# Moving a residual, two layer norms and a weight split around the hand-over from cross attention to a gated mixture

## What was changed

Four things move; no arithmetic is added or taken away.

- The norms of batches 0 and 1 for stage 3 go from steps 13 and 17 of stage 2 to steps 14 and 18 (`NORM3`), that is one step later.
- The norm of batch 2 goes from ahead of the first gates to behind their last part, ahead of `gates_out3(0)`. The residual of batch 3 goes behind the first gated product of the mixture, and its norm behind the second. The mixture's transposes and gates of the second half move by a step with it (`LN3`, `LOGITS3`, `GATES3`).
- The load of the mixture's weights is waited for before the two next loads are issued.
- The five split pieces go from steps 5, 7, 9, 11 and 13 of stage 2 to steps 3 to 7.

```diff
-        TURN_U, W3 = 5, [5, 7, 9, 11, 13]
+        TURN_U, W3 = 5, [3, 4, 5, 6, 7]
+        NORM3 = [14, 18]
...
-        LN3, LOGITS3, GATES3 = [0, 2], 4, 10
+        LN3, LOGITS3, GATES3 = [0, 3], 5, 11
...
             sp.dma_start(w2place[:, 0:n], packed["mixw"]).then_inc(load["mixw"], 16)
+            sp.wait_ge(load["mixw"], 16)
             for pk, (name, n) in LATER.items():
...
-                if i == 2:
+                if i == 3:
                     norms3(1)
...
-                    if due(i, TURN_N) is not None:
+                    if s == 4 and due(i, TURN_N) is not None:
                         ln_norm(s + 1, due(i, TURN_N))
-                        if s == 2 and due(i, TURN_N) == 1:
+                    if s == 2 and i in NORM3:
+                        ln_norm(3, NORM3.index(i))
+                        if i == NORM3[1]:
                             norms3(0)
                     if s == 2 and 0 <= i - UNITS - lag < 4:
                         logits3(0, i - UNITS - lag)
-                    if due(i, TURN_R) is not None:
+                    if due(i, TURN_R) is not None and (s == 4 or due(i, TURN_R) < 3):
                         residual(s, due(i, TURN_R))
...
             def mixture3():
                 logits3(0, 4)
+                ln_norm(3, 2)
                 gates_out3(0)
                 for i in range(UNITS3):
...
                     if i == 0:
+                        residual(2, 3)
+                    if i == 1:
+                        ln_norm(3, 3)
                         norms3(1)
```

## The program it belongs to

```python
# x: 4 batches x 256 tokens x 128 channels, ctx_1024: 4 x 64 x 128, all float32
x = x + tanh(g_xattn[0]) * _L0_xattn_ref(_layernorm(x), ctx_1024, ...)
x = x + tanh(g_ffn[0]) * _L0_ffn_ref(_layernorm(x), ...)
x = x + tanh(g_xattn[1]) * _L1_xattn_ref(_layernorm(x), ctx_1024, ...)   # stage 2
x = x + tanh(g_ffn[1]) * _L1_ffn_ref(_layernorm(x), ...)                 # stage 3
...

def _L1_ffn_ref(hidden_states, sim_matrix, gates, q_proj, k_proj, v_proj, o_proj):
    def _gating(hidden_states, sim_matrix, gates):
        logits = _normalize(flat, -1) @ _normalize(sim_matrix, 0) - sigmoid(gates)
        gated = relu(logits)
        ...                                    # at least 2 experts, then a softmax over the active ones
        return softmax(masked_logits, axis=-1)
    rw = _gating(hidden_states, sim_matrix, gates)
    q = einsum('bte,bted->btd', rw, einsum('btc,ecd->bted', hidden_states, q_proj))   # k, v alike
    attn = softmax(causal(q @ k.T * scale)) @ v
    return einsum('bted,edc->btc', attn[:, :, None, :] * rw[..., None], o_proj)
```

## Where the time went without the edit

| what | value |
|---|---|
| time, median of 3 runs | 525.89 us (523.25 to 526.28) |
| the profiled execution | 524.62 us, span 522.7 us |
| busy share of PE, DVE, ACT, POOL | 84%, 65%, 48%, 45% |
| 217 to 226 us, end of stage 2: PE busy, granted clock | 7.22 of 9 us, 0.81 |
| 226 to 236 us, first gates: PE busy, granted clock | 0.26 of 10 us, 0.56 |
| 226 to 236 us, first gates: DVE busy | 8.02 of 10 us |
| 236 to 244 us, first expert steps: PE busy, granted clock | 6.53 of 8 us, 0.50 |
| 262 to 300 us, later expert steps: PE busy, granted clock | 35.43 of 38 us, 1.00 |

### Profiler output for the unedited kernel

How to read it: one execution, slowest core, us unless ns; L and a number is a source line. 1 busy time by engine, 2 the same in 40 slices (tenths; PEclk the granted TensorE clock), 3 DMA queues, 4 the chain that set the end, 5 groups by cost and what they waited for, 6 DMA issues and landing times.

```text
span 522.7 us, 7124 instructions
## 1 busy us (share of the span) xinstructions
PE 437.0 (84%) x2386; PEld 330.0 (63%) x2386; DVE 338.5 (65%) x870; ACT 248.8 (48%) x528; POOL 235.9 (45%) x206
## 2 busy tenths in 40 slices
PE   4777998889899889628798986978887999888897
PEld 3656886568688445416586665944454598646696
DVE  5687464858894478674853849777755600699943
ACT  1575766556576468402234332025553377144441
POOL 1345987967778433214575565044420000234520
PEclk9797999999999989866999999889997899899889
DMA  8500000000000470000000000030000000000001
GB/s 350 236 1 0 2 1 2 0 0 2 0 2 0 165 321 1 1 0 2 1 1 1 0 1 0 2 112 0 1 3 0 0 1 2 0 2 0 1 1 40
DMA packets 2195, 16.39 MB, mean 31 GB/s; under 512 B 368, under 2 KB 1008, under 8 KB 1264
## 3 DMA queue, kind: packets, MB, share of 16 engines
q1 hardware_dynamic: 2160, 15.94, 7.7%
HBM read 15.42 MB, written 0.52 MB: 30 GB/s over the span
## 4 chain that ended last, share of the span: by engine, by line
PE 41%; POOL 22%; DVE 21%; issue 11%; ACT 3%; DMA 1%; POOLq 0%; DVEq 0%; ACTq 0%
POOL rounded_scores L448 8%; PE banks L828 5%; POOL pair L448 4%; POOL rounded_probsT L448 4%; PE banks L835 2%; PE banks L976 2%; PE banks L977 2%; PE banks L978 2%; DVE smax L1891 2%; DVE ln_h L1605 2%; PE banks L1034 2%; PE banks L1085 2%; PE banks L1093 2%; DVE ln_stats L1589 2%; POOL ln_rstd L396 1%
## 5 line engine op out<-in xcount | busy, mean ns | idle before, releaser
L396 POOL TENSOR_TENSOR ln_rstd<-ln_var_eps,half_neg 128x2 f32<-128x2 f32 x32 | 22.5, 703 | 138.3 <-DVE ln_var_eps L1594 138.2
L1823 DVE TENSOR_TENSOR scores<-region,banks 128x512 f32<-128x512 f32 x64 | 43.7, 684 | 40.8 <-ACT region L1446 18.3
L1446 ACT ACTIVATE region<-banks 128x512 f32<-128x512 f32 x68 | 40.7, 599 | 34.5 <-PE banks L739 31.4
L1361 ACT ACTIVATE scores<-scores 128x512 f32<-128x512 f32 x48 | 30.3, 630 | 55.2 <-DVE scores L1892 34.0
L448 POOL TENSOR_TENSOR rounded_scores<-scores,rounded_probsT 128x512 fp32r<-128x512 f32 x32 | 42.3, 1324 | 11.1 <-ACT rounded_probsT L1453 11.0
L835 PEld LDWEIGHTS banks<-in_first,scores 128*128 128x128 f32 x192 | 25.1, 150 | 32.6 <-issue 15.2
L1623 DVE SCALAR_TENSOR_TENSOR in_first<-banks,tanh_gain,in_first 128x256 f32<-128x256 f32 x32 | 15.2, 475 | 39.7 <-PE banks L1116 29.2
L1496 ACT CAST rounded_probsT<-scores 128x512 fp32r<-128x512 f32 x32 | 19.8, 620 | 40.0 <-PE banks L978 22.0
L835 PE MATMUL banks<-in_first,scores 128*128 128x128 f32 x192 | 31.5, 290 | 8.4 <-ACT scores L1361 5.4
L1453 ACT CAST rounded_probsT<-scores 128x512 fp32r<-128x512 f32 x48 | 29.5, 615 | 9.7 <-DVE scores L1823 9.7
L482 POOL TENSOR_TENSOR rounded_scores<-scores,rounded_probsT 128x512 fp32r<-128x512 f32 x21 | 26.9, 1285 | 15.1 <-ACT rounded_probsT L1496 13.2
(11 more groups left out here) (312 smaller groups left out, 1219.6 us busy)
## 6 DMA issues: line engine op xcount, KB each, us to landing
in_moe0a<-p_moe0a SPq DMA_DIRECT2D x1, 2176.0 KB, 12.1
in_moe0b<-p_moe0b SPq DMA_DIRECT2D x1, 2176.0 KB, 16.8
w_high<-p_mixw SPq DMA_DIRECT2D x1, 2080.0 KB, 7.9
in_moe0a<-p_moe2a SPq DMA_DIRECT2D x1, 2048.0 KB, 12.4
in_moe0b<-p_moe2b SPq DMA_DIRECT2D x1, 2048.0 KB, 17.8
w_high<-p_gqa SPq DMA_DIRECT2D x1, 1408.0 KB, 5.8
in_first<-p_first SPq DMA_DIRECT2D x1, 1228.0 KB, 5.5
in_attn<-p_attn SPq DMA_DIRECT2D x1, 993.0 KB, 7.5
```

Source lines behind the costliest of these rows:

```text
L1361: A(S[:, i % 6, :], S[:, i % 6, :], ACT.Exp, scale=1.0 if s == 4 else SCALE[s])\
L1446: A(H1[:, i % 2, :], PS[:, 6 + i % 2, :], ACT.Gelu_apprx_tanh).then_inc(sig["h1"], 1)
L1823: tt(Hg[:, i % 2, :], H1[:, i % 2, :], PS[:, 4 + i % 2, :], ALU.mult).then_inc(sig["hg"], 1)
```

## Timing with the edit

Faster: a run takes 1.6% less time than it did.

The changed kernel takes 517.05 us (median of 4 runs, 516.19 to 517.7) against 526.09 us (median of 4) before: a ratio of 0.9839, 95% interval 0.9802 to 0.9877, 9.0 us faster. That lies just under the low end of the predicted range, 517.2 us; as a share of the 525.89 us before, that low end is 0.9835, and the ratio of 0.9839 lies just inside. The same code in a second comparison took 518.64 us against 524.86 us, ratio 0.9853 (0.9816 to 0.9891). One of its four runs, 524.46 us, fell in a slow state, and the ratio is taken from the fast runs alone.

A forecast was written before the change was run, and what follows sets the result against it. The prediction took VectorE's list to set the pace where the change acts. Its terms, -2.0 - 5.2 + 0.2 + 1.5 + 0.2 = -5.3 us, gave 520.6 us, with a range of 517.2 to 524.0.

The forecast's parts named there:

- Norms one step later: Stage 2, step 13: with the split in steps 3 to 7 too, VectorE's 1.97 us wait goes, about -2.0 us.
- Batch 2's norm and batch 3's residual and norm behind the gates: First gates: 2.1 us before the logits and 3.1 us between gate parts leave VectorE's path, together -5.2 us.
- Batch 2's norm in the shadow of the gates' transposes: At the gates' transposes: 1.3 us of norm work fills that time and costs about 0.2 us.
- GpSimd does batch 3's deviation ahead of the first low part: After the first gated product: the deviation, 0.7 us, delays the first low part; TensorE waits, +1.5 us.
- the late norm: Slower side: crowded casts, late residual and norm, and TensorE's clock rising later end near 528 us; slower by over 1%: 0.05.
- denser casts on ScalarE: Stage 2: denser casts, together with the gates' steps moved by one, cost +0.2 us.
- the sum of 5.3 us: All terms together: -2.0 - 5.2 + 0.2 + 1.5 + 0.2 = -5.3 us.
- most of the 5.3 us would reach the end: Whole kernel: TensorE is near full load afterwards, so most of the -5.3 us should reach the end.

## Looking back

### Why the prediction was right in direction and off in three of its steps

Positions below are counted from the start of VectorE's maximum in step 13 of stage 2, each in its own trace. "First logits" are the start of the mixture's first gates on VectorE.

The main cause is shown for the stretch in which the change acts: VectorE's list ahead of the first gates of the mixture became 9.3 us shorter (its last part starts at 16.97 us instead of 26.24 us). In both traces of the changed kernel 5.6 us of that are left when the first expert matmul starts, and 3.0 us at the cast of the last expert step. The two parts of it:

- **Norms one step later: 3.9 us up to the first logits.** In the kernel before, VectorE reached batch 0's norm while GpSimd still had the last weight split and then the reciprocal deviation to do, and stood idle 1.97 us. The prediction gave 2.0 us for this, and 2.06 us were measured by step 15. It left out the rest of stage 2, another 1.8 us. Batch 1's norm had waited as well, 0.81 us, and does not once it stands behind other work. With only the norms of batches 0 and 1 moved one step on, the first logits came 3.88 us earlier, as much as with the split moved as well; with only the split moved, 2.74 us. So the prediction was also wrong to credit the earlier split together with the norms' step.
- **Batch 2's norm and batch 3's residual and norm behind the gates: 5.2 us predicted, 5.4 us measured** (9.27 us for the whole change less 3.88). With these moves alone, and stage 2 as before, the last part of the gates came 4.52 us earlier, so the two parts do not simply add up. Batch 2's norm in the shadow of the gates' transposes was put at 0.2 us and costs 0.07 us (9.27 us ahead at the last part of the gates, 9.20 us at the first gated product).

Two terms of what comes back:

- **GpSimd does batch 3's deviation ahead of the first low part: 1.5 us predicted, 1.42 us measured.**
- **Missed: 2.2 us more before the first expert matmul.** The prediction saw the late norm only as a way to the slower side. TensorE's transposes of batch 3 stand ahead of the first expert's matmuls and waited 3.92 us for the norm. The norm's two VectorE instructions took 2.50 us instead of 0.60 us, each ending just after one of GpSimd's 1.26 us subtractions. With batch 3's deviation put behind the first low part, and its norm, transposes and gates two steps later, the transposes waited for nothing and the first expert matmul came 2.4 us earlier. That kernel took 515.36 us, against 518.64 us for the changed kernel on the same chip; the intervals of their ratios overlap.

The extra 0.2 us for denser casts on ScalarE is nothing: from the start of stage 2 to step 13 both kernels take 29.85 us. So the sum of 5.3 us meets the 5.6 us at the first expert matmul by luck: two missed terms, 1.8 us gained and 2.2 us given back, nearly cancel.

**Off as well: that most of the 5.3 us would reach the end.** The prediction reasoned that TensorE is near full load behind the first experts. At the cast of the 12th expert step 4.6 us are left; no run explains that loss of 1 us. Between the casts of the 23rd and the 25th step the changed kernel loses another 1.6 us. TensorE waits 1.65 us there in both kernels. Behind that wait the clock stays at 1.00 in the kernel before. The first line is TensorE's matmul with the idle time ahead of it, the second a stretch behind it: busy us (instructions) of PE, PEld, DVE, ACT and POOL, then granted clock, DMA share and GB/s.

```profile
282.67 0.46 PE L907 MATMUL banks<-region 64*128 64x128 f32 x2 [1.65 <-ACT region L1511]
284.00:286.00 2.00, 2.00 (x11) 1.61 (x10) 1.39 (x3) 0.93 (x3) 0.27 (x1) 1.00 0.00 0
```

In the changed kernel it is 0.55 and 0.60:

```profile
275.73 0.46 PE L909 MATMUL banks<-region 64*128 64x128 f32 x2 [1.65 <-ACT region L1513]
276.00:278.00 2.00, 2.00 (x7) 1.51 (x6) 1.46 (x4) 0.00 (x0) 0.12 (x1) 0.55 0.00 0
278.00:280.00 2.00, 2.00 (x7) 1.59 (x6) 0.17 (x1) 0.48 (x1) 0.00 (x0) 0.60 0.00 0
```

Why the clock falls in the one and not in the other is open.

The measured difference, 9.0 us and in the second comparison 6.2 us, is more than these 3.0 us. The two traces of the changed kernel are 8.3 and 5.7 us shorter than the one trace of the kernel before: 2.4 and 2.6 us ahead of step 13's maximum, 3.0 us in both from there to the last expert cast, and 2.9 and 0.1 us behind it. What lies outside the middle part is not settled: the same code of stage 1 ended anywhere from 173.40 to 176.22 us in eight traces, the latest being the kernel before, and the two traces of the changed kernel end 2.9 us apart behind the mixture.

Part of the 1.8 us that the prediction left out comes with the clock. In the kernel before TensorE stood idle 1.57 and 1.73 us around step 14, and the clock was lower right behind (stretches in the same form):

```profile
212.00:216.00 4.00, 0.70 (x11) 0.29 (x10) 3.83 (x13) 1.04 (x3) 0.00 (x0) 1.00 0.01 2
216.00:222.00 6.00, 5.33 (x44) 3.55 (x44) 3.76 (x16) 3.21 (x8) 0.70 (x1) 0.72 0.00 0
```

With only the norms and the residual around the gates moved, which keeps those waits, the clock was 0.51 in the like stretch:

```profile
212.00:218.00 6.00, 6.00 (x42) 3.87 (x43) 2.96 (x12) 2.60 (x6) 0.69 (x1) 0.51 0.00 0
```

In the six traces in which VectorE does not wait at step 13 it stayed at 1.00 from 212 to 218 us, as in the changed kernel:

```profile
212.00:218.00 6.00, 4.19 (x43) 2.90 (x42) 5.36 (x26) 3.16 (x8) 1.68 (x2) 1.00 0.00 1
```

With only the split moved, VectorE's list from step 15 on is that of the kernel before, and 0.7 of the 1.8 us are gained there all the same. They lie in VectorE's wait for TensorE ahead of batch 1's residual, 1.19 us before and 0.50 us with the split moved; the four matmuls that it waits for took 1.06 us before and 0.61 us then. Before, then with the split moved:

```profile
218.67 0.48 DVE L1623 SCALAR_TENSOR_TENSOR in_first<-banks,tanh_gain,in_first 128x256 f32<-128x256 f32 x1 [1.19 <-PE banks L687]
220.97 0.60 DVE L1605 TENSOR_SCALAR ln_h<-in_first,ln_mean_var,ln_rstd 128x128 f32<-128x128 f32 x2 [0.81 <-POOL ln_rstd L396]
```

```profile
213.16 0.48 DVE L1624 SCALAR_TENSOR_TENSOR in_first<-banks,tanh_gain,in_first 128x256 f32<-128x256 f32 x1 [0.50 <-PE banks L688]
215.46 0.60 DVE L1606 TENSOR_SCALAR ln_h<-in_first,ln_mean_var,ln_rstd 128x128 f32<-128x128 f32 x2 [0.81 <-POOL ln_rstd L397]
```

The other 1.1 us come only with the norms' step. That TensorE's idle time is what lowered the clock is not shown: no run changed it and nothing else, and behind the single wait of 1.65 us told of above the clock stayed at 1.00 in the kernel before.

### What to carry to other kernels

When an engine waits for a small result that another engine's queue produces, move the consumer one step on in its own list before rearranging the producer's queue: here that alone gave the whole gain of its half up to the first expert matmul. Work taken out of one engine's critical list has to land where nobody waits for it; follow its result to the next engine, here the transposes ahead of the first expert matmuls, before counting the gain, and read it once more at the end of the next stage: of 5.6 us at the first expert matmul 3.0 us were left at the last expert step. Compare two traces from a common event near the change, since identical code ahead of it may already stand 2 us apart.

### What was not expected of the hardware

VectorE's instructions with one SBUF source can be held for as long as a GpSimd instruction runs. The norm on 128x128 took 0.60 us for two with GpSimd idle, and 2.50 us for two while GpSimd ran two subtractions from 230.35 to 232.83 us; in the kernel before, a copy of 64 columns took 0.20 us at 227.78 us and 1.20 us at 248.08 us, under a GpSimd instruction of 1.30 us that had begun at 247.93 us. The Trainium skill, "SBUF — State Buffer", section "Who interferes with whom", says that only the port pair which VectorE and GpSimd share causes contention, and that it is an exclusive lock. By that rule the trace agrees: each of the two norm instructions, 1.28 and 1.30 us, ended about 0.1 us after a GpSimd subtraction did.
